# Attention of layers 0, 2 and 3: score products of four heads in direct sequence, fillers between groups, maxima turned in two halves

### What does this kernel compute?

```python
# layer 0: causal softmax attention
scores = jnp.einsum('bhqk,bhsk->bhqs', q, k) / jnp.sqrt(jnp.float32(dk))
scores = jnp.where(causal_mask, jnp.float32(-1000000000.0), scores)
weights = jax.nn.softmax(scores, axis=-1)
ctx = jnp.einsum('bhqs,bhsk->bhqk', weights, v)
return ctx.transpose(0, 2, 1, 3).reshape(b, s, d) @ Wo + bo
# layer 2: the same without a mask, with a residual and a norm of its own
attn = jax.nn.softmax(jnp.einsum('bhqd,bhkd->bhqk', q, k) / np.sqrt(HEAD_DIM), axis=-1)
# layer 3: causal, the numerator with turned queries and keys, the denominator without
num = jnp.exp(jnp.einsum('bhqd,bhkd->bhqk', q_rot, k_rot) * scale)
den = jnp.sum(jnp.exp(jnp.einsum('bhqd,bhkd->bhqk', q, k) * scale), axis=-1, keepdims=True)
attn = jnp.where(causal[None, None], num / den, 0.0)
```

### What was edited?

In both score functions the waits for the places of both pairs, and then the masks of all four heads, move ahead of the loops; the eight products of a group follow each other, with no filler among them. `KEEP` is gone; `AFTER` has the number of fillers between groups (two in level 0, three in level 2, none in level 3). The maxima of groups 0 and 1 are transposed behind `first_score(0, 2)`, those of groups 2 and 3 behind `score(0, 0)`, each into its own half of `turn`; `negmax` and its signal have two halves, and `add_negmax` of the first half stands between the maxima of pairs 4 and 5. Ahead of `first_score(0, 2)` TensorE now waits for all heads. The six tables of level 0 stand on VectorE three ahead of and three behind the copy of `v`. The order of the second scores and the weighings is written out and stays as it was; the waits for all of `q_aug` behind `score(0, 0)` and for `v` ahead of `first_score(0, 1)` in levels 0 and 2 are gone, since `score` waits for its own half and `turn_negmax` for `v`.

```diff
-KEEP = {0: (1, 1), 2: (1, 1), 3: (1, 2)}
-WARM = {0: (14, 2, 8, 7, 6), 2: (24, 2, 10, 9, 8), 3: (14, 2, 6)}
+AFTER = {0: 2, 2: 3, 3: 0}
+WARM = {0: (14, 2, 8, 3), 2: (24, 2, 10, 3), 3: (14, 2, 6)}
...
+                for pair in (2 * g, 2 * g + 1):
+                    pe.wait_ge(*freed("first", pair))
+                if cut:
+                    for pair in (2 * g, 2 * g + 1):
+                        for side in range(2):
+                            nc.tensor.matmul(kinds2(bank("first", pair)[:, side, :])[:, :, 0:P], ident_bf[:, :],
...
                 for t in range(T):
                     for j in range(GROUPS):
                         pair = 2 * g + j // 2
                         to = bank("first", pair)[:, j % 2, :]
-                        if t == 0 and j % 2 == 0:
-                            pe.wait_ge(*freed("first", pair))
...
-                        if j % 2 == 1:
-                            warm(KEEP[level][0], last_bank if g == 0 else turn[:, SEQ:SEQ + P] if softmax or g > 1 else pvT[:, 0, 0:P])
...
-            def turn_negmax(step):
+            def turn_negmax(step, half):
...
-                pe.wait_ge(*sig("negmax", step, PAIRS))
+                pe.wait_ge(*sig("negmax", step, PAIRS // 2 * (half + 1)))
...
                 first_score(0, 0)
-                pe.wait_ge(*sig("v", 0, 1))
-                for g in range(1, GROUPS):
-                    first_score(0, g)
+                warm(AFTER[level], last_bank)
+                first_score(0, 1)
+                pe.wait_ge(*sig("heads", 0, GROUPS))
+                warm(AFTER[level], pvT[:, 0, 0:P])
+                first_score(0, 2)
+                turn_negmax(0, 0)
+                warm(AFTER[level], pvT[:, 0, 0:P])
+                first_score(0, 3)
+                warm(AFTER[level], pvT[:, 0, 0:P])
+                score(0, 0)
+                turn_negmax(0, 1)
                 warm(WARM[level][3], pvT[:, 0, 0:P])
-                turn_negmax(0)
-                warm(WARM[level][4], pvT[:, 0, 0:P])
+                score(0, 1)
+                weigh(0, 0)
+                score(0, 2)
+                weigh(0, 1)
+                score(0, 3)
+                weigh(0, 2)
+                turn_weighed(0, 0)
             else:
...
+                score(0, 0)
+                first_score(0, 1)
+                pe.wait_ge(*sig("v", 0, 1))
+                score(0, 1)
+                first_score(0, 2)
+                weigh(0, 0)
+                score(0, 2)
+                first_score(0, 3)
+                weigh(0, 1)
+                score(0, 3)
+                weigh(0, 2)
+                turn_weighed(0, 0)
...
             copy_v(0)
+            if level == 0:
+                for i in range(DEPTH // 2, DEPTH):
+                    chip.stack.table(dve, i)
             for i in range(PAIRS):
                 reduce(0, i)
-                if level == 0 and i < DEPTH:
-                    chip.stack.table(dve, i)
+                if softmax and i == PAIRS // 2:
+                    add_negmax(0, 0)
             if softmax:
-                add_negmax(0, 0)
                 add_negmax(0, 1)
```

More of the change, by code:

```diff
@@ L989, in first_score @@
                         to = bank("first", pair)[:, j % 2, :]
-                        if t == 0 and j % 2 == 0:
-                            pe.wait_ge(*freed("first", pair))
-                            if cut:
-                                for side in range(2):
-                                    nc.tensor.matmul(kinds2(bank("first", pair)[:, side, :])[:, :, 0:P], ident_bf[:, :],
-                                                     mask[:, :].rearrange("p (o s) -> p o s", o=1).to_broadcast([P, T, P]),
-                                                     start=True, stop=False, skip_group_check=True)
                         band = slice(BAND * j, BAND * (j + 1))
@@ L1032, in score @@
                     pe.wait_ge(*sig("k_heads", step, 2))
+                for pair in (2 * g, 2 * g + 1):
+                    pe.wait_ge(*freed("last", pair))
+                if causal and not cut:
+                    for pair in (2 * g, 2 * g + 1):
+                        for side in range(2):
+                            nc.tensor.matmul(kinds2(bank("last", pair)[:, side, :])[:, :, 0:P], ident_bf[:, :],
+                                             maskT[:, :].rearrange("p (o s) -> p o s", o=1).to_broadcast([P, T, P]),
+                                             start=True, stop=False, skip_group_check=True)
                 for t in range(T):
@@ L1036, in score @@
                         to = bank("last", pair)[:, j % 2, :]
-                        if t == 0 and j % 2 == 0:
-                            pe.wait_ge(*freed("last", pair))
-                            if causal and not cut:
-                                for side in range(2):
-                                    nc.tensor.matmul(kinds2(bank("last", pair)[:, side, :])[:, :, 0:P], ident_bf[:, :],
-                                                     maskT[:, :].rearrange("p (o s) -> p o s", o=1).to_broadcast([P, T, P]),
-                                                     start=True, stop=False, skip_group_check=True)
                         band = slice(BAND * j, BAND * (j + 1))
@@ L1053, in score @@
                             ins.then_inc(sig["scores"], 1)
-                        if j % 2 == 1:
-                            warm(KEEP[level][1], turn[:, SEQ:SEQ + P] if g else pvT[:, 0, 0:P])
             def weigh(step, g):
@@ L1120, in _ @@
                 project_v(0)
-            for g in range(GROUPS):
-                score(0, g)
-                if not softmax and g + 1 < GROUPS:
-                    first_score(0, g + 1)
-                if g == 0:
-                    pe.wait_ge(*(sig("q_aug", 0, 2) if softmax else sig("v", 0, 1)))
-                if g > 0:
-                    weigh(0, g - 1)
-                if g == 3:
-                    turn_weighed(0, 0)
+                score(0, 0)
[10 more added lines that the diff above has]
+                turn_weighed(0, 0)
             weigh(0, 3)
@@ L1383, in add_negmax @@
                 for g in (2 * half, 2 * half + 1):
-                    ins = nc.vector.scalar_tensor_tensor(q_aug[:, step % ROOM, g, :], turn[:, 0:SEQ], tiles["aug_of"][:, g:g + 1],
+                    ins = nc.vector.scalar_tensor_tensor(q_aug[:, step % ROOM, g, :], turn[:, half * SEQ:(half + 1) * SEQ], tiles["aug_of"][:, g:g + 1],
                                                          q_heads[:, step % ROOM, g, :], ALU.mult, ALU.add)
@@ L1419, in _ @@
                 rotate(0)
+            if level == 0:
+                for i in range(DEPTH // 2):
+                    chip.stack.table(dve, i)
             copy_v(0)
+            if level == 0:
+                for i in range(DEPTH // 2, DEPTH):
+                    chip.stack.table(dve, i)
             for i in range(PAIRS):
                 reduce(0, i)
[L1423 to L1424 removed]
+                if softmax and i == PAIRS // 2:
+                    add_negmax(0, 0)
             if softmax:
[L1426 removed]
                 add_negmax(0, 1)
```

20 lines of the change are left out of this document (11 added, 9 removed).

### Where does the old version spend its time?

One profiled execution on the slowest core, in us unless ns is written; L12 is line 12 of the kernel. 1 busy time (PEld: TensorE's weight loads), 2 busy tenths in 40 slices (PEclk: granted clock), 3 DMA queues, 4 the chain that ended last, 5 costly groups with the idle time before them and its releaser, 6 DMA issues. The chain is left out here.

```text
span 1023.6 us, 26674 instructions; the slowest of 8 cores (1011.1 to 1023.6 us)
## 1 busy us (share of the span) xinstructions
PE 853.7 (83%) x11056; PEld 641.2 (63%) x11056; DVE 554.0 (54%) x1158; ACT 471.5 (46%) x769; POOL 250.4 (24%) x319
## 2 busy tenths in 40 slices
PE   5979794837988898988879958999988898768978
PEld 5866683624666676666666526766666676657647
DVE  1235223234777777767734046777777777443225
ACT  2521241223665656666621335666666566521322
POOL 0010001313443334433310043333443334001000
PEclk8999796966999999999989968999999999978989
DMA  6251001001141414252124001243341411141000
GB/s 163 70 160 70 1 1 37 2 0 42 39 143 43 148 39 147 58 154 55 38 59 171 1 17 34 56 160 80 106 145 42 148 38 43 39 124 33 1 0 6
DMA packets 35240, 69.49 MB, mean 68 GB/s; under 512 B 8488, under 2 KB 13360, under 8 KB 35120
## 3 DMA queue, kind: packets, MB, share of 16 engines
q1 hardware_dynamic: 35120, 67.80, 22.5%
HBM read 43.68 MB, written 0.13 MB: 43 GB/s over the span
## 5 line engine op out<-in xcount | busy, mean ns | idle before, releaser
L2634 POOL TENSOR_TENSOR stage_halves<-stage_raw,stack_tables 128x1024 f32<-128x1024 f32 x48 | 118.6, 2470 | 225.7 <-ACT stage_raw L2502 225.7
L2705 DVE TENSOR_REDUCE stage_norm<-stage_square 128x16 f32<-128x1024 f32 x48 | 58.0, 1209 | 22.1 <-ACT stage_square L2509 22.1
L2653 POOL TENSOR_TENSOR stage_rstd<-stage_var,minus_half 128x1 f32<-128x1 f32 x24 | 33.5, 1395 | 141.7 <-DVE stage_var L2746 141.7
L2325 PE MATMUL stage_wide<-ident,stage_qk 128*128 128x128 f32 x384 | 54.7, 289 | 14.2 <-DVE stage_qk L2677 11.7
L2715 DVE TENSOR_REDUCE stage_negmax<-stage_team 128x8 f32<-128x512 f32 x48 | 33.2, 691 | 59.5 <-PE stage_team L2345 59.5
L2677 DVE TENSOR_TENSOR stage_qk<-stage_qk,stage_rnorm 128x1024 f32<-128x1024 f32 x48 | 58.8, 1225 | 9.8 <-POOL stage_rnorm L2648 9.6
L2389 PEld LDWEIGHTS stage_team<-ident 128*128 128x128 f32 x416 | 55.9, 195 | 11.7 <-issue 11.7
L533 PE MATMUL stage_h_psum<-stage_xT,experts_w_up 128*128 128x256 f32 x192 | 56.4, 422 | 7.3 <-DMA experts_w_down<-in_L_w_down 6.8
L2689 DVE TENSOR_TENSOR stage_halves<-stage_raw,stack_tables 128x512 f32<-128x512 f32 x96 | 61.9, 686 | 0.0
L2389 PE MATMUL stage_team<-ident 128*128 128x128 f32 x416 | 60.3, 278 | 0.1
L2698 DVE TENSOR_TENSOR stage_qk<-stage_halves 128x1024 f32<-128x1024 f32 x48 | 58.6, 1220 | 0.7
(11 more groups left out here) (314 smaller groups left out, 1791.7 us busy)
## 6 DMA issues: line engine op xcount, KB each, us to landing
stage_v_win<-stage_v SPq DMA_DIRECT2D x144, 130.0 KB
stack_wq<-in_T_wq SPq DMA_DIRECT2D x12, 512.0 KB, 6.4
stack_wk<-in_T_wk SPq DMA_DIRECT2D x12, 512.0 KB, 7.5
stack_wv<-in_T_wv SPq DMA_DIRECT2D x12, 512.0 KB, 8.4
stack_wo<-in_T_wo SPq DMA_DIRECT2D x12, 512.0 KB, 8.9
stack_w<-in_T_w SPq DMA_DIRECT2D x12, 341.0 KB, 7.5
stage_v_win<-stage_v SPq DMA_DIRECT2D x48, 65.0 KB
stack_w<-in_T_w SPq DMA_DIRECT2D x12, 192.0 KB, 6.9
```

The source lines that it names most:

```text
L2325: ins = nc.tensor.transpose(tiles8(wide)[:, i, :], qk[:, n, i * P:(i + 1) * P], chip.ident[:, :])
L2634: nc.gpsimd.tensor_tensor(to, heads, cos, ALU.mult).then_inc(att["by_cos"], 1)
L2705: nc.vector.tensor_reduce(norm2[:, n, :], square[:, n, :].rearrange("p (h d) -> p h d", d=LD), AX.X, ALU.add)\
```

### How long did it take before?

| | |
|---|---|
| median of 3 runs | 1030.73 us (1029.95 to 1040.33) |
| the profiled execution | 1025.53 us, span of its slowest core 1023.6 us |
| spans of its 8 cores | 1011.1 to 1023.6 us |
| PE busy | 853.7 us (83%), 11056 matrix products |
| DVE busy | 554.0 us (54%) |
| ACT busy | 471.5 us (46%) |
| POOL busy | 250.4 us (24%) |

### Did it help?

Faster: a run takes 6.3% less time than it did.

The changed kernel takes 968.9 us (median of 4 runs) where the kernel before took 1030 to 1035: a ratio of 0.937 with a 95% interval of 0.928 to 0.946, faster. The forecast was 976, its own range 966 to 986. The profiled execution took 969.6 us, of which 967.5 are the span of its slowest core, against 1025.5 and 1023.6: 56.1 us less by the spans, 54.6 forecast. Some executions of every kernel are disturbed and take some per cent longer: the ratios here, and all ratios and times of the runs further down, leave those out.

A forecast was written before the change was run, and what follows sets the result against it. TensorE, 100% busy in the score loops with fillers inside groups, was taken as the bound; savings of 17.1, 19.6 and 19.2 less 1.3 for waits give -54.6, from 1025.5 to 970.9, plus 5.2: 976 us, range 966 to 986.

The forecast's parts named there:

- TensorE was the bound, through the fillers: Score stretches: TensorE 100% busy, everything else waits; a pair and a half with filler takes 1.05 us, four heads 4.20.
- A group costs 1.05 and 0.84, four masks 0.63: Score groups without inner filler: 1.05 us at 256/256 columns, 0.84 at 256/128; four masks 0.63.
- (b): Score groups: four heads run as two and two, streaming paid twice; +15 us, 991; chance 0.09.
- (c): Score groups: heads don't run together, a group costs 5.04 or 4.20 us; 1053, slower; chance 0.03.
- (d): Score loops: the change doesn't do it, since the ring, not TensorE, already paces; 1030 us; chance 0.02.
- The periods: Score loops: 2.46 us for layer 2 maxima, 2.26 its exponentials, 2.73 in layer 0, 4.72 a layer 3 round.
- Layer 0's weighing takes over as the late wait: Layer 0, between groups 1 and 2: weighing of group 0 waits for two limited pairs, ending at 84.7.
- The tables are hidden: Layer 0, VectorE: six tables around the copy of v lie in idle time; uncovered, three cost at most 0.68 each.
- The copies come 17.1, 19.6 and 19.2 us earlier: First copies of weighed values in layers 0, 2 and 3: savings of 17.1, 19.6 and 19.2 us.
- The clock stays at 1.00 over all three loops: Score loops of layers 0, 2 and 3: granted clock holds 1.00 (2.4 GHz), with no time added for a fall.
- rival (a): Score loops: clock falls inside them as TensorE is busy only some 70%; +24 us, 1000; chance 0.13.
- From the profiled execution to the median: Whole kernel: profiled 970.9 us, plus 5.2 by which the median of runs is higher, gives 976.

The follow-up runs named there:

- e5: Changed kernel with the old fillers put back inside its groups, in both score functions: 1036.5 us, 1.005 of the kernel before.
- e1: Kernel before the change with only its fillers inside the groups left out (KEEP all zero): 977.5 us, 0.951.
- e9: Changed kernel with the two loops inside a group exchanged, both query halves of a head behind each other: 972.0 us, 0.935.
- e6: Changed kernel with layer 0's six tables back behind the first six maxima: 974.1 us, 0.936.
- e3: Changed kernel with three fillers after every group of layer 3 that no weighing follows (six places): 969.6 us, 0.941.
- e8: Changed kernel without fillers between the groups of layers 0 and 2 and behind the second turn: 987.4 us, 0.948.
- e2: Changed kernel with each pair waiting for its own place, masked and multiplied alone: 965.2 us, 0.937.
- b1: e2's pairs, but in layer 0's first scores groups of four with the first pair's masks ahead of the second wait: 963.6 us, 0.936.
- b2: b1, and layer 2's second turn of maxima behind its second group of scores, without the three fillers behind it: 964.8 us, 0.938.

### Why was the prediction right, and where it was not?

- **TensorE was the bound, through the fillers.** Right, by `e5` and `e1` from both sides.
- **A group costs 1.05 and 0.84, four masks 0.63.** 1.07, 0.87 (71.46 to the next weights at 72.33) and 0.64. The reason given, heads in direct sequence as in the weighing, was too narrow: `e9` has them in another sequence at 1.10. Rivals (b), (c) and (d) are out. The Trainium skill (TensorE: Matmul & The Clock Gate, Part 3, "Measured speedup vs the span model") has four row tiles at 3.07 times one, which would have made the group up to 0.21 + 1.09 = 1.30, an estimate. The measured 1.07 does not show that loss.
- **The periods.** 2.54 in layer 2's maxima against 2.46, 2.34 in its exponentials against 2.26, 2.66 in layer 0 against 2.73, 4.79 in layer 3 with the clock up against 4.72. The term that was mis-sized is the release: 0.06 in the sum, 0.16 in layer 2 (first maximum over at 527.65 + 1.18 = 528.83, weights at 528.99). Over the chains the periods come out some 0.6 us longer than the sum had them, under the 1.3 put aside for two waits a group. Other terms were shorter: layer 0's first limits took 1.28 instead of 1.53, and layer 3's masked keys were ready 2.47 us behind the first product (903.32 + 1.89 against 902.74, core 0) instead of 2.78.
- **Layer 0's weighing takes over as the late wait.** Right: 0.78 us on the limits. **The tables are hidden.** Right, with 0.83 us of cover; in the loop they cost 2.0 (`e6`).
- **The copies come 17.1, 19.6 and 19.2 us earlier.** 17.6 in layer 0, 19.3 in layer 2; in layer 3 19.5 where the clock held and 17.3 on the seven other cores. With the clock up that is 56.3 us, 0.4 more than the 55.9 forecast before the 1.3 was taken off; on seven cores it is 54.2. That 54.2 stands so near to the forecast 54.6 is in part luck: a fall of the clock worth 2.2 us, which the sum put at nothing, took the place of the 1.3 that the waits did not need.
- **The clock stays at 1.00 over all three loops.** This step failed, in layer 3: rival (a), at 0.13, came true in one layer of three. It cost 2.2 us on each of seven cores: on core 1 rounds of 5.51 (910.21 to 915.72) and 6.23 instead of 4.79. `e3` shows that fillers between the groups, which layer 3 has none of, prevent it; `e8` shows that layers 0 and 2 would have gone the same way without theirs. But fillers are not the only way: `e1`, `e2`, `b1` and `b2` have none in layer 3 either, and their clock held there on all eight cores. In them a pair, or the first half of a group, starts on its own wait, and TensorE's waits in the loop are at most 0.74 us long; in the changed kernel, which waits for both pairs first, they are up to 1.19. `e2` differs from the changed kernel in nothing but this and the order inside a group, which by `e9` does not matter. So moving the waits together, which the prediction took as free but for 0.06 a wait, opened the pauses in which the clock fell. The fillers between groups were costed at nothing, which is right for what they take, but I had not seen that they hold the forecast up: without them the kernel takes 15 us more. The Trainium skill, same page, "A second HAM failure mode: psum-queue depth-cycling", has pauses between groups that cycle through PSUM banks send the clock back and forth. The windows of `e8` and of layer 3 agree with it. The price by rows is 1 to 5 us a stage. Rival (a) had 6 to 7 and the tail besides, as it took the clock to be down throughout; on core 1 it was down for 6.8 of 21.9 us.
- **From the profiled execution to the median.** 970.9 forecast, 969.6 measured. The 5.2 us added for the gap between profiled run and median were wrong: after the change the two are 0.7 apart. That is most of the 7 us by which the forecast was high. The gap before was spread, and not an offset to carry over: in the six runs of the kernel before that the ratios of the first two groups go by, it took 1025.1 to 1033.2, so the profiled 1025.5 lay at the low end.

### What carries over to other kernels?

A filler that keeps the clock up has its place in a wait, not between products that could run side by side: one full-array product among row-tiled ones cost 0.42 us itself and kept the next heads from starting. When it is taken out, look at the gaps that open and close them, by fillers there or by letting each part of a group start on its own wait, or the clock takes part of the gain back. And a group should be as large as the engine that paces wants it: four heads where TensorE paces, a pair with its own wait where the reader does.

### What did the runs show of the hardware?

TensorE does not work off products of different rows in the order of the program. With pairs in layer 3 (`e2`), the products of L1007 stand behind all of L1048's in the program, and run between them (the same on all eight cores):

```profile
909.34 0.48 PE L1048 MATMUL stage_ring<-stage_flat,stage_k_heads 32*128 32x256 f32 x2
909.37 0.48 PE L1007 MATMUL stage_ring<-stage_k_heads,stage_flat 32*128 32x256 f32 x2
909.66 0.38 PE L1048 MATMUL stage_ring<-stage_flat,stage_k_heads 32*128 32x256 f32 x2
909.69 0.38 PE L1007 MATMUL stage_ring<-stage_k_heads,stage_flat 32*128 32x256 f32 x2
```

Heads 2 and 3 of one group share the array with heads 0 and 1 of the next, 0.03 us apart. Two pairs in a row, with nothing to wait for between them, cost what a group of four costs: the first two of layer 2 take 1.09 us in the same run (529.34 to the filler at 530.43), where Theory A of the pairs had 1.26. That is why pairs need not lose anything where no mask stands between them.

And a busy TensorE is not always a fast one. With the fillers back (`e5`), core 5 had its clock at 0.50 for 58 us of layer 3, recorded as busy without a pause, where the same program on core 4 had 1.00:

```profile
936.00:992.00 56.00, 56.00 (x224) 33.61 (x222) 10.01 (x9) 12.02 (x13) 0.00 (x0) 0.50 0.00 1
```
```profile
945.00:985.00 40.00, 40.00 (x294) 25.53 (x291) 9.76 (x10) 15.05 (x17) 2.57 (x2) 1.00 0.00 1
```

That chain took 64.96 us instead of 39.15. A trace shows it on one core of one run. In two more of the five runs behind the 1036.5 a single core stands out in the same way (1034.4 and 1035.1 us at a mean clock of 0.906 and 0.908, all others at 0.919 and up); that it is the same there is not shown, and what decides it is open.
